# A preference for the stages ahead of the heads in the planned order of a two-layer audio tower

## The edit

While the first part is planned, a step that belongs to a piece of tdnn, norm0, qkv or maxima is ranked as if it could start 0.3 us sooner than it can. Its real start is kept for the bookkeeping. The pieces, their dependencies, their assumed durations and the plan of the second layer stay as they are. The instructions are the same but for their order on each engine and the number of matmuls that `keep_busy` adds.

```diff
+AHEAD = .3
 ATTENTION0 = ["tdnn", "norm0", "qkv", "maxima", "heads", "out0", "norm1", "route"]
+HEADS_AT = sum(len(WORK[n]) for n in ATTENTION0[:ATTENTION0.index("heads")])
...
                     if when is not None:
-                        key = (max(when, free[e]), r)
+
+                        start = max(when, free[e])
+                        key = (start - (AHEAD if names[0] == "tdnn" and k < HEADS_AT else 0), r, start)
                         if best is None or key < best[0]:
                             best = key, e, r, k, i, us
         if best is None:
             break
-        (when, _), e, r, k, i, us = best
+        (_, _, when), e, r, k, i, us = best
```

## What the kernel has to compute

```python
h = relu(einsum('btk,ok->bto', windows_of_5(x), W) + b)            # "tdnn"
h = h + attention(layernorm(h)) + layernorm(h)                      # 8 heads of 64, softmax over all 371 keys
routes = argmax(softmax(layernorm(h) @ Ws + bs))                    # one of 8 experts for each row
h = h + prob_max * expert_ffn[routes](layernorm(h))
h = h + sliding_window_attention(layernorm(h))                      # 8 heads of 16, 65 keys
h = h + gated_ffn(attention2(norm(layernorm(h))))                   # 2 heads, causal; all 8 experts, gelu
```

## The kernel as it stood

| | |
|---|---|
| median of three executions | 2498.78 us |
| the profiled execution's own time | 2492.4 us |
| its span | 2490.6 us |
| mean granted TensorE clock | 0.900 |
| PE (TensorE matmul) busy | 2193.8 us, 88% |
| DVE (VectorE) busy | 1588.4 us, 64% |
| ACT (ScalarE) busy | 1105.3 us, 44% |
| POOL (GpSimd) busy | 397.9 us, 16% |

### Its profile

The page is one execution under the profiler, slowest core; times in us unless marked ns, Lnnn a source line. Parts: engine busy times, 40 slices in busy tenths (PEclk is TensorE's granted clock), DMA queues, the critical chain, the costliest instruction groups (busy, mean ns, idle before and its releaser), DMA issues. The chain is left out here.

```text
span 2490.6 us, 36389 instructions
## 1 busy us (share of the span) xinstructions
PE 2193.8 (88%) x13232; PEld 1364.1 (55%) x13232; DVE 1588.4 (64%) x3383; ACT 1105.3 (44%) x2321; POOL 397.9 (16%) x463
## 2 busy tenths in 40 slices
PE   5989898998898985997887888888888799999998
PEld 2545454554444543785555665566556466666665
DVE  6365556655555552455565656656665399999998
ACT  4555555554445552333243334333433255555554
POOL 0011111100001000002222122211120022222222
PEclk7998888888888887998798998999999699999999
DMA  4010000010000000111000000000000111111111
GB/s 142 7 26 17 23 23 23 23 53 20 20 20 22 18 16 20 53 56 49 10 11 16 19 27 23 17 13 11 10 16 11 54 39 62 62 62 62 62 62 37
DMA packets 62885, 82.10 MB, mean 33 GB/s; under 512 B 12454, under 2 KB 57046, under 8 KB 60278
## 3 DMA queue, kind: packets, MB, share of 16 engines
q1 hardware_dynamic: 54708, 63.40, 8.8%
q0 software_dynamic: 5168, 14.51, 1.8%
q10 hardware_dynamic: 2834, 1.88, 0.2%
HBM read 49.97 MB, written 13.83 MB: 26 GB/s over the span
## 5 line engine op out<-in xcount | busy, mean ns | idle before, releaser
L1895 ACT ACTIVATE s_arena<-bank,s_m_b 128x371 f32<-128x371 f32 x512 | 254.6, 570 | 240.5 <-PE bank L1851 238.4
L1921 DVE TENSOR_TENSOR s_arena<-s_arena 128x742 f16<-128x742 f32 x256 | 290.3, 1134 | 8.8
L792 PE MATMUL bank<-s_arena,s_V 128*128 128x371 f32 (+1 forms) x768 | 266.9, 483 | 13.7 <-ACT s_arena L918 13.6
L792 PEld LDWEIGHTS bank<-s_arena,s_V 128*128 128x128 f32 (+1 forms) x768 | 141.0, 192 | 98.3 <-issue 29.9
L994 DVE TENSOR_REDUCE s_Mx<-bank 128x2 f32<-128x742 f32 x192 | 172.0, 924 | 26.0 <-PE bank L760 24.0
L1849 PE MATMUL bank<-s_arena,s_up_hi 128*128 128x371 f16 x512 | 165.5, 323 | 6.2 <-DMA s_arena<-yT_lo_all 6.2
L1948 POOL TENSOR_TENSOR s_arena<-s_arena 128x371 f32<-128x371 f32 x112 | 116.1, 1037 | 321.7 <-DVE s_arena L1930 321.5
L1864 PE MATMUL bank<-s_arena,s_down 128*128 128x371 f16 x512 | 165.3, 323 | 1.2 <-DVE s_arena L1921 1.2
L1850 PE MATMUL bank<-s_arena,s_up_hi 128*128 128x371 f16 x512 | 165.6, 323 | 0.0
L1851 PE MATMUL bank<-s_arena,s_up_lo 128*128 128x371 f16 x512 | 165.5, 323 | 0.0
L1861 PE MATMUL bank<-s_arena,s_down 128*128 128x371 f16 x512 | 164.6, 321 | 0.3 <-DVE s_arena L1919 0.3
(11 more groups left out here) (298 smaller groups left out, 4687.2 us busy)
## 6 DMA issues: line engine op xcount, KB each, us to landing
s_arena<-gateT_all SPq DMA_DIRECT2D x16, 1484.0 KB, 6.6
s_arena<-s_arena SPq DMA_DIRECT2D x160, 96.0 KB, 2.1
s_down<-in_m_W POOLq DMA_DIRECT2D x3, 2048.0 KB, 8.0
s_arena<-sorted_x SPq DMA_DIRECT2D x54, 64.0 KB, 1.8
sorted_y<-s_arena SPq DMA_DIRECT2D x54, 64.0 KB, 1.5
s_rows_in<-in_x SPq DMA_DIRECT2D x14, 187.5 KB, 2.4
s_h0T<-s_arena SPq DMA_DIRECT2D x128, 1.5 KB
s_Wo<-in_m_W POOLq DMA_DIRECT2D x8, 256.0 KB, 3.1
```

Of the source, the lines that this page charges most:

```text
L792: n = mm(bank[:, z.b + 3, 0:T], z.V[0:ROWS[k], k, hd // 2, D0 * (hd % 2):D0 * (hd % 2) + 2 * D0], z.P[0:ROWS[k], hd % 2, k, :], start=k == ...
L1895: nc.scalar.activation(d.hid[:, c, :], hid_bank(n, c), ACT.Gelu_apprx_tanh, bias=res["m1_b1"][:, e, c:c + 1]).then_inc(s["gelu_done"], 1)
L1921: v.tensor_tensor(d.hid_lo[:, some, :], d.hid[:, some, :], d.hid_hi[:, some, :], ALU.subtract)\
```

## Timing with the edit

The edit hardly moved the run time (-0.47%).

The changed kernel takes 2488.55 us (median), the kernel before 2499.5 us in the same series: a ratio of 0.9953, 95% interval 0.9938 to 0.9969. That is 11 to 12 us less, where 52 us were forecast.

The account below looks back on a forecast made before the run. TensorE limits the heads; in the other half its matmuls wait for VectorE's reductions, bounding the gain at about 10.7 us a period. Of 4.4 us, 3.5 net for 15 periods is 52: 2498.8 - 52 = 2447 us, between 2380 and 2505.

Parts of the forecast that it names:

- Two halves of a period, TensorE the limit in the heads and VectorE in the rest: First part, each 57.95 us: TensorE limits the heads, its matmuls later wait for reductions; at most about 10.7 us winnable.
- The younger sequence's wait in norm shrinks from 4.92 us, and norm, qkv and then some reductions move into the heads; about five of twelve reductions leave the bad half, 4.4 us: First part: gaining the 4.92 us lets about five reductions of 0.88 us each run in the older sequence's heads, 4.4 us.
- the bad half: Part of each period, 559.43 to 575.51 us: younger sequence's reductions run with older one's output, norm and routing; TensorE waits.
- Heads end somewhat later; net 3.5 us a period: Heads: ScalarE, at 8.07 of 10 us, serves qkv first, so they end later; 3.5 us net for 15 periods, 52 us.
- The rival: reductions ahead of the older sequence's output delay it: Output and routing delayed, TensorE gaps in heads: 2 us more each period, 2529 us; chance of over 1% slower 0.13.
- Ties and near ties go to the younger sequence: First part's planned order: ties went to the older sequence; now ties and near ties go to the younger; no separate size.

## Looking back

### Why the prediction was wrong

The measured outcome is 0.47% faster (ratio 0.9953, 0.9938 to 0.9969), 11 to 12 us of 2499.5. The prediction said 52 us, from 3.5 us in each of 15 steady periods. That the kernel did become faster is luck: the periods gave nothing, and the gain comes from a place that the sum did not hold.

**Main cause.** The steady rate did not change: 116.0 us for two sequences before and after. The new order took qkv (the projections to queries, keys and values) out of the older sequence's heads, where VectorE's work for it was free, and put it where it is paid for. With each of the eight VectorE subtractions of one kind in qkv done twice (0.55 us each), the old order's steady pair stayed at 116.0 us and the kernel grew by 15 us, all of it ahead of the steady stretch. The same addition in the new order took the pair to 129.7 us and the kernel from 2488.6 to 2578.2 us. In TensorE's waits of the first part the exchange is nearly even: the waits for the reductions of the maxima fell by 29.6 us (68.3 to 38.7), while those for the eviction of V rose by 14.1 us (0.4 to 14.5), those for qkv's subtractions on VectorE by 7.1 (5.5 to 12.6) and those for ScalarE's evictions in qkv by 6.9 (1.0 to 7.9). In a steady pair TensorE's idle time went from 12.0 to 12.8 us.

**The gain there is comes from the end of the first part.** The last sequence's choice of experts came 27.5 us behind the one before instead of 51.5 us, because its heads could begin 16.8 us ahead of that choice instead of 5.6 us behind it: 22.4 of the 24.0 us. The start paid 11.2 us for it. With the preference for the last two sequences alone the kernel was at 0.9966 (0.9949 to 0.9982) of the kernel before; with it for all but those two, at 1.001 (0.9992 to 1.0028).

Step by step:

- *Two halves of a period, TensorE the limit in the heads and VectorE in the rest*: this was right, and it is why moving work between them looked worth 10.7 us a period at most.
- *The younger sequence's wait in norm shrinks from 4.92 us, and norm, qkv and then some reductions move into the heads; about five of twelve reductions leave the bad half, 4.4 us*: this is the step that failed. None left it. The wait shrank to 1.56 us and the stages ahead of the heads became 21 us shorter (61.0 to 40.0). But they also began later. A sequence starts only when the older owner of its slot has finished, and that one's output, norm and routing now stood behind the twelve reductions. Before, tdnn began 3 us ahead of the other sequence's last step before its heads; after, 14 and 22 us behind it in turn. So no reduction came into the heads, and the twelve ran in one block of 10.7 us, right behind 9.4 us of qkv. The stretch that VectorE fills grew from the 16.1 us of the reductions and what ran between them to the 21.1 us from 491.0 to 512.1 us. The price of a reduction was right (10.73 us for twelve, where 0.88 us each was taken). The waits were read too low: besides the 41.2 us, another 27.1 us of TensorE's waits in the kernel before were for the last reductions of a sequence.
- *Heads end somewhat later; net 3.5 us a period*: no row gave the 0.9 us that this takes off the 4.4. Heads and output together grew by 18 us, from 40.6 to 59.0. The forecast treated the heads as nearly unchanged, but they and the output now share VectorE with qkv and the reductions of the other sequence. Net 0.0 us.
- *The rival: reductions ahead of the older sequence's output delay it*: the delay was there, yet the period did not grow. With the preference taken from the reductions' stage alone, that block was gone and the older sequence's choice came 2 us behind the end of the younger one's maxima, not 9 and 17 us; the steady sequence still took 58.0 us, and the kernel was at 1.0026 (1.0006 to 1.0046) of the kernel before. So no gain was found in an earlier release alone.
- *Ties and near ties go to the younger sequence*: the two do not act alike. With a preference that turns exact ties alone the kernel was 1.4% slower (ratio 1.0119 to 1.0163), a pair at 122.9 us.
- *The ends of the phase* were not in the sum at all, and they hold the whole gain.

The Trainium skill, page "Perfetto Trace Analysis", section Optimization Strategy, says that where the most contended engine changes over time, interleaving those regimes may improve a kernel. The prediction made that argument from the rows. The traces here agree that the regimes exist (VectorE 2.22 of 10 us in the heads, 8.66 in the rest) and show an order that gained nothing in the steady stretch, as it shortened one wait and lengthened others.

**What stays open** is why three orders as different as the old one, the new one and the one without a preference for maxima all come to 116.0 us for a pair. It is hardly chance, for the steady distance looks tied to TensorE's granted clock. In the kernel before, the distances from one choice to the next drew near 58.0 us from below (57.2, 57.6, 57.8, 57.9, 58.0); in the kernel with the preference for the last two sequences alone, from above (58.4, 58.2, 58.1, 58.1, 58.0). In the kernel before, the clock stood at 0.50, the 1.2 GHz level, for 17 us in each period, 58.0 us apart, and at 1.00, the 2.4 GHz level, for the other 41 us. In the 17 us TensorE was busy for 13.2 and VectorE for 12.0, in the 41 us TensorE for 38.8 (the stretch, its length, then busy us of PE, PEld, DVE, ACT and POOL, clock, DMA share, GB/s):

```profile
794.90:811.90 17.00, 13.19 (x52) 5.14 (x51) 11.94 (x32) 3.43 (x3) 4.02 (x4) 0.50 0.04 12
811.90:852.90 41.00, 38.82 (x189) 23.75 (x188) 20.03 (x41) 27.06 (x62) 0.88 (x1) 1.00 0.08 20
852.90:869.90 17.00, 13.17 (x52) 5.13 (x51) 11.97 (x33) 3.43 (x3) 4.01 (x4) 0.50 0.05 13
```

And the steady pairs that were measured took 116.0, 122.9 or 129.7 us, 6.8 us apart. So orders that would differ by a few us may have settled on the same 116.0 us. That is a rival for why the steady pair did not move, beside the exchange of waits, and no run held the clock fixed to part them. It does not explain the doubled subtractions in the old order, where TensorE's busy time and clock stayed as they were, but the 13.6 us in the new order may be rounded up by it. How 0.3 us instead of exact ties saves 7 us in a pair was not taken apart.

### What to carry to other kernels

In a pipeline of few slots, shortening a stage helps only if the next user of the slot does not start later by the same amount: measure where each stage begins as well as how long it takes. Before moving work, ask on which engine it is free at its present place; adding a copy of it in both orders answers that at once. And read start, steady stretch and end of a phase apart, with one milestone for each unit of work: here a change of 0.5% was nothing in the steady stretch, 11 us lost at the start and 24 us won at the end. Where such distances settle on the same value in orders that share little, look at the clock before calling them equal.

### What the runs showed of the hardware that was not expected

**Most of a longer pair was a lower clock.** With the doubled subtractions in the new order, 8.8 us more VectorE work in a pair of sequences made the pair 13.6 us longer. TensorE's idle time rose by only 1.6 us (12.8 to 14.4), but its busy time on the same work rose from 103.24 to 115.17 us, as the mean granted clock of the pair fell from 0.90 to 0.80. At granted clock 0.50, the 1.2 GHz level, qkv's 384-column matmuls of the changed kernel started 0.32 us apart; at 1.00, the 2.4 GHz level, 0.16 us apart:

```profile
552.94 0.53 PE L686 MATMUL bank<-s_hT,s_Wk_hi 128*128 128x384 f16 x1
553.26 0.53 PE L687 MATMUL bank<-s_hT,s_Wk_lo 128*128 128x384 f16 x1
...
673.46 0.33 PE L686 MATMUL bank<-s_hT,s_Wk_hi 128*128 128x384 f16 x1
673.62 0.33 PE L687 MATMUL bank<-s_hT,s_Wk_lo 128*128 128x384 f16 x1
```

The Trainium skill, page "TensorE: Matmul & The Clock Gate", section "Wait — 56ns, not 53.3ns?", gives N / 1.2 GHz cold and N / 2.4 GHz plus 2.5 ns warm from start to start, for N = 384 an estimate of 0.320 and 0.1625 us. The trace agrees to its 0.01 us.

**One disturbance that the old order did not have.** In the changed kernel the choices of experts of sequences 7 and 8 are 68.0 us apart and those of 8 and 9 are 55.6, where the pattern gives 62.1 and 54.0: 7.5 us lost once. With the preference for all but the last two sequences the same two distances were 71.2 and 55.7 us, so it is no accident of one execution. In that stretch GpSimd's transfer of 2 MB of weights runs at the same time as the next sequence's start, and TensorE then drops to the low clock earlier in the cycle than in its neighbours (stretches of 10 us, then the same columns as for the 17 us of low clock above):

```profile
540.00:550.00 10.00, 8.90 (x39) 4.72 (x37) 5.74 (x10) 7.77 (x18) 0.00 (x0) 0.96 0.60 220
550.00:560.00 10.00, 9.28 (x24) 4.15 (x23) 6.46 (x12) 5.53 (x11) 0.00 (x0) 0.53 0.18 39
```

The kernel before makes the same transfer at 530 to 540 us (198 GB/s there) and its distances stay at 57.9 and 58.0 us. That the transfer is the cause was not tried.
